# Message passing and experts on one core: x2 in a ring stored per tile, second transposes one tile later, second one-hots on ScalarE

**Profiler page.** The page is one execution under the profiler, slowest core; times in us unless marked ns, Lnnn a source line. Parts: engine busy times, 40 slices in busy tenths (PEclk is TensorE's granted clock), DMA queues, the critical chain, the costliest instruction groups (busy, mean ns, idle before and its releaser), DMA issues. The chain is left out here.

```text
span 1089.8 us, 19275 instructions
## 1 busy us (share of the span) xinstructions
PE 714.1 (66%) x4059; PEld 469.5 (43%) x4060; DVE 714.3 (66%) x2014; ACT 485.7 (45%) x1030; POOL 635.3 (58%) x583
## 2 busy tenths in 40 slices
PE   4933434343443335566666288169999999999995
PEld 2621212221221213333333166037777777777773
DVE  3776849696686968876767477945555555555553
ACT  2534434453453435454545144225555454554552
POOL 6767777776776767777777442224344344344342
PEclk9965555555555555555555599579999999999998
DMA  8877787786877768766766376732222222222210
GB/s 252 286 238 240 225 290 223 280 282 202 307 236 257 275 208 306 267 223 214 235 220 214 116 252 198 278 141 42 35 35 42 41 37 44 44 39 44 38 15 1
DMA packets 80161, 188.68 MB, mean 173 GB/s; under 512 B 14283, under 2 KB 44962, under 8 KB 77790
## 3 DMA queue, kind: packets, MB, share of 16 engines
q1 hardware_dynamic: 45772, 114.00, 29.3%
q0 software_dynamic: 32272, 71.54, 25.5%
q10 hardware_dynamic: 2050, 2.49, 0.7%
HBM read 105.30 MB, written 84.57 MB: 174 GB/s over the span
## 5 line engine op out<-in xcount | busy, mean ns | idle before, releaser
L617 POOL DMA_INDIRECT arena<-h_rows,arena x383 | 412.5, 1077 | 139.1 <-issue 83.3
L1020 DVE SCALAR_TENSOR_TENSOR arena<-arena 128x256 f32<-128x256 f32 x416 | 198.6, 477 | 127.8 <-ACT arena L760 92.3
L760 ACT ACTIVATE arena<-arena 128x256 f32<-128x256 f32 x416 | 189.7, 499 | 125.6 <-DMA arena<-h_rows,arena 124.0
L1436 POOL DMA_INDIRECT xs<-ffn_in,q_tok x56 | 58.5, 1045 | 188.3 <-ACT xs L1519 187.1
L1613 PE MATMUL ps<-arena,xs 128*128 x1344 | 156.1, 273 | 2.2 <-DVE xs L1551 2.2
L1589 PE MATMUL ps<-arena,xs 128*128 x672 | 155.6, 382 | 0.9 <-DVE xs L1532 0.9
L1613 PEld LDWEIGHTS ps<-arena,xs 128*128 128x128 f16 x1344 | 130.1, 98 | 31.9 <-issue 7.3
L1551 DVE SCALAR_TENSOR_TENSOR xs<-ps,sh,xs 128x512 f16<-128x512 f32 x112 | 78.9, 746 | 86.8 <-ACT xs L1512 86.8
L1503 ACT ACTIVATE xs<-xs 128x512 f32<-128x512 f32 x112 | 70.6, 630 | 101.5 <-DVE xs L1542 100.0
L1031 DVE TENSOR_SCALAR arena<-arena 128x128 bf16<-128x128 bf16 x416 | 111.4, 268 | 0.0
L1443 POOL DMA_INDIRECT out_dram<-xs,q_tok x56 | 88.6, 1583 | 32.9 <-ACT xs L1519 17.0
(11 more groups left out here) (250 smaller groups left out, 1055.0 us busy)
## 6 DMA issues: line engine op xcount, KB each, us to landing
running_max<-arena SPq DMA_DIRECT2D x104, 512.0 KB
arena<-in_L_ffn_W_dram SPq DMA_DIRECT2D x16, 1024.0 KB, 6.7
w_parts<-arena SPq DMA_DIRECT2D x8, 1024.0 KB, 10.4
arena<-h_rows,arena POOLq DMA_INDIRECT x383, 3.8
arena<-w_parts SPq DMA_DIRECT2D x5, 1024.0 KB, 7.3
arena<-in_L_ffn_b_dram SPq DMA_DIRECT2D x1, 4096.0 KB, 15.5
early_columns<-arena SPq DMA_DIRECT2D x4, 896.0 KB, 5.0
ffn_in<-arena SPq DMA_DIRECT2D x1, 3300.0 KB, 11.7
```

The source lines that it names most:

```text
L617: pool.indirect_dma_start(gath[:, s, :], None, h_dram, bass.IndirectOffsetOnAxis(index, 0), bounds_check=last_h, oob_is_err=False)\
L760: act.activation(run[:, k, s, :], gath[:, s, :], ACT.Copy, scale=col(w_e, g * G + s)).then_inc(s_scaled, 1)
L1020: dve.scalar_tensor_tensor(out=run[:, k, s, :], in0=before, scalar=col(flag, g * G + s), in1=run[:, k, s, :], op0=ALU.add, op1=ALU.max).th ...
```

**Starting point.**

- time, median of 3 runs: 1091.74 us (1090.23 to 1095.61)
- profiled execution: 1091.55 us, span 1089.8 us
- neighbour stage: about 617 to 673 us
- queues built: 692.9 to 712.2 us
- first gather of the experts: 713.96 us

**Computes.**

```python
# xn = layernorm(x)
h = relu(xn @ W_pool.T + b_pool)
m = h[src] * edge_weight                            # 53125 rows of 256
neigh = segment_max(m, dst)                         # 3125 rows
x1 = x + xn @ W_self.T + b_self + neigh @ W_neigh.T + b_neigh
x2 = layernorm(x1)
logits = x2 @ Wg + bg                               # 8 experts
top_w, top_i = top_k(logits, 2); top_w = softmax(top_w)
w_dense = sum(one_hot(top_i, 8) * top_w[..., None], axis=1)
for e in range(8):                                  # hidden width 1024
    out += w_dense[:, e:e+1] * (gelu(x2 @ W1[e] + b1[e]) @ W2[e] + b2[e])
return x1 + out
```

**Modification.** x2 no longer stands whole: it goes through a ring of four tiles, and each tile is stored on the SyncE queue as soon as it is normalized. The 8 weights per token are stored by themselves, 32 bytes per row. b1 is loaded expert by expert, five of the eight in the pipeline. TensorE's second transposes come one tile later, and VectorE's operations on two tiles are interleaved. The distances for the second row one-hots are made by ScalarE, one tile at a time with Abs, in the place of one GpSimd subtraction per half. The token buffers of the experts' stage move to another place, and GpSimd clears them ahead of that stage.

```diff
...
@@ -189,6 +186,7 @@
         at[0] = ARENA - (MIDDLE + LATE) * KH * D
         ng = carve([NG, D])
         x2T = carve([2, KD, P])
+        x2_ring = carve([XR, D])
         st2 = carve([NT, 6])
         mean_var2 = carve([NT, 2])
         rstd2 = carve([NT])
@@ -210,6 +208,7 @@
         nowhere = carve([NT])
         half_i = carve([2, 2, NT], I32)
         half_h = carve([2, 2, NT], F16)
+        low_second = carve([NT])
         code_h = carve([NT + 1], F16)
         w12 = carve([2, NT])
         assert at[0] <= ARENA - 4 * D
@@ -392,15 +391,15 @@
         s_nst, s_var2, s_std2, s_rstd2 = (sem("statistics2_taken"), sem("variances2_ready"), sem("deviations2_ready"),
                                           sem("rstd2_ready"))
         s_x2 = sem("x2_ready")
-        s_x2p, s_x2T, s_x2s = sem("x2_transposed"), sem("x2T_ready"), sem("x2_stored")
+        s_x2p, s_x2T, s_x2s = sem("x2_transposed"), sem("x2T_ready"), sems("x2_stored", XR)
         s_gu = sem("gate_product")
         s_r = sem("routing_vector_chain")
         s_dif, s_th, s_wd = sem("top2_difference"), sem("tanh_ready"), sem("dense_weights_ready")
         s_mem, s_rk = sem("members_ready"), sem("ranks_ready")
         s_hf, s_or = sem("slot_halves_ready"), sem("second_row_one_hots_ready")
-        s_ds, s_da = sem("row_distances_ready"), sem("row_distances_absolute")
+        s_da, s_tok0 = sem("row_distances_ready"), sem("token_buffers_cleared")
         s_z, s_oq, s_qd = sem("queue_constants_ready"), sem("queue_one_hots_ready"), sem("queues_complete")
-        s_w = sem("expert_inputs_loaded")
+        s_w, s_wds = sem("expert_inputs_loaded"), sem("dense_weights_stored")
         qr = [0]
         out_v = out[0:(NT - 1) * P, :].rearrange("(t p) d -> p t d", p=P)
 
@@ -411,11 +410,12 @@
         xs_flat = xs[:, :, :].rearrange("p t d -> p (t d)")
         ROWS = NT * P
         oh_row = xs_flat[:, 0:ROWS].bitcast(F16).rearrange("p (c t j) -> p c t j", c=2, t=NT)
-        distance = xs_flat[:, ROWS + NT * MOE_TILES:ROWS + NT * MOE_TILES + ROWS // 2].bitcast(F16)\
-            .rearrange("p (t j) -> p t j", t=NT)
+        TG_AT = ROWS + NT * MOE_TILES + 8
+        tg = xs_flat[:, TG_AT:TG_AT + RING * XW].rearrange("p (u d) -> p u d", d=XW)
         oh_col = xs_flat[:, ROWS:ROWS + NT * MOE_TILES].bitcast(F16).rearrange("p (c t j) -> p c t j", c=2, t=NT)
         W2_EVERY = 4
-        W_LOADS = EARLY + 3
+        W_LOADS = EARLY + 2 + NEXP
+        B1_DURING = tuple(range(5, NT, 4))
         TG, TR, TT, TQ = 2, 3, 1, 0
 
         FIRST, LAST = 0, NEXP - 1
@@ -531,6 +531,14 @@
                     sp.wait_ge(s_rst[k], 16 * PARTS * (GROUPS // 2))
                 sp.wait_ge(s_w2s, 16 * NEXP)
 
+                def keep_x2(n):
+                    sp.wait_ge(s_x2, n + 1)
+                    sp.dma_start(tile_of(x2_v, n)[:, 0:D], x2_ring[:, n % XR, :]).then_inc(s_x2s[n % XR], 16)
+
+                def load_b1(e):
+                    sp.dma_start(b1_s[:, e, :], b1[e:e + 1, :].rearrange("e h -> (e h)").partition_broadcast(P))\
+                      .then_inc(s_w, 16)
+                sp.wait_ge(s_js, 16)
                 for n in range(NT):
                     sp.wait_ge(s_x1, n + 1)
                     if n < NT - 1:
@@ -544,14 +552,21 @@
                     if n % W2_EVERY == W2_EVERY - 1 and e < EARLY:
                         sp.dma_start(w2_p[:, e:e + 1], w2_split[e:e + 1].rearrange("e p k -> p e k"))\
                           .then_inc(s_w, 16)
+                    if n in B1_DURING:
+                        load_b1(B1_DURING.index(n))
+                    if n:
+                        keep_x2(n - 1)
+                keep_x2(NT - 1)
+                for e in range(len(B1_DURING), NEXP):
+                    load_b1(e)
                 sp.wait_ge(s_wd, 1)
-                sp.dma_start(x2_v, x2_all).then_inc(s_x2s, 16)
+                sp.dma_start(x2_v[:, :, D:XW], cand).then_inc(s_wds, 16)
                 sp.wait_ge(s_hf, 1)
+                sp.wait_ge(s_wds, 16)
                 sp.dma_start(w2_p[:, EARLY:NEXP - LATE], w2_split[EARLY:NEXP - LATE].rearrange("e p k -> p e k"))\
                   .then_inc(s_w, 16)
-                sp.wait_ge(s_x2s, 16)
-                sp.dma_start(b1_s.rearrange("p e h -> p (e h)"),
-                             b1.rearrange("e h -> (e h)").partition_broadcast(P)).then_inc(s_w, 16)
+                for r in range(XR):
+                    sp.wait_ge(s_x2s[r], 16 * len(range(r, NT, XR)))
                 sp.wait_ge(s_x1s, 16 * NT)
 
             @block.gpsimd
@@ -650,13 +665,8 @@
                                             bounds_check=last_row, oob_is_err=False).then_inc(s_ng[n % NG], 16)
                 pool.iota(iota_h[:, :], [[1, P]], base=0, channel_multiplier=0,
                           allow_small_or_imprecise_dtypes=True).then_inc(s_z, 1)
-                pool.wait_ge(s_z, 1)
                 pool.wait_ge(s_x1s, 16 * NT)
-                pool.wait_ge(s_hf, 1)
-                for a, b in HALVES:
-                    each = [P, b - a, P]
-                    pool.tensor_tensor(distance[:, a:b, :], half_h[:, 0, 1, a:b].unsqueeze(2).to_broadcast(each),
-                                       iota_h[:, :].unsqueeze(1).to_broadcast(each), ALU.subtract).then_inc(s_ds, 1)
+                pool.memset(tg[:, :, :], 0.0).then_inc(s_tok0, 1)
 
             @block.scalar
             def _(act):
@@ -789,20 +799,25 @@
                     act.activation(x2T[:, n % 2, :, :].rearrange("p c t -> p (c t)"), ps[:, n % 2, 0:D],
                                    ACT.Copy).then_inc(s_x2T, 1)
                 evac_n(0)
-                for n in range(NT + 1):
-                    if n:
+                for n in range(NT + 2):
+                    if 1 <= n <= NT:
                         deviation(n - 1)
                     if n + 1 < NT:
                         evac_n(n + 1)
-                    if n:
-                        evac_x2(n - 1)
+                    if n >= 2:
+                        evac_x2(n - 2)
                 act.wait_ge(s_dif, 1)
                 act.activation(th, th, ACT.Tanh, scale=0.5).then_inc(s_th, 1)
+                act.wait_ge(s_z, 1)
+                act.wait_ge(s_x1s, 16 * NT)
+                act.wait_ge(s_hf, 1)
                 for h, (a, b) in enumerate(HALVES):
-                    act.wait_ge(s_ds, h + 1)
-                    act.activation(distance[:, a:b, :], distance[:, a:b, :], ACT.Abs).then_inc(s_da, 1)
+                    for n in range(a, b):
+                        last = act.activation(oh_row[:, 1, n, :], iota_h[:, :], ACT.Abs, scale=-1.0,
+                                              bias=low_second[:, n:n + 1])
+                    last.then_inc(s_da, 1)
                     act.wait_ge(s_da, h + 1)
-                    act.activation(oh_row[:, 1, a:b, :], distance[:, a:b, :], ACT.Relu, scale=-1.0,
+                    act.activation(oh_row[:, 1, a:b, :], oh_row[:, 1, a:b, :], ACT.Relu, scale=-1.0,
                                    bias=ones[:, 0:1]).then_inc(s_or, 1)
 
             @block.vector
@@ -1096,22 +1111,34 @@
 
                 def norm(n):
                     dve.wait_ge(s_rstd2, n + 1)
-                    dve.tensor_scalar(x2_all[:, n, 0:D], xs[:, n, 0:D], mean_var2[:, n, 0:1], rstd2[:, n:n + 1],
+                    if n >= XR:
+                        dve.wait_ge(s_x2p, n - XR + 1)
+                        dve.wait_ge(s_x2s[n % XR], 16 * (n // XR))
+                    dve.tensor_scalar(x2_ring[:, n % XR, :], xs[:, n, 0:D], mean_var2[:, n, 0:1], rstd2[:, n:n + 1],
                                       ALU.subtract, ALU.mult).then_inc(s_x2, 1)
 
                 def add(n):
                     dve.wait_ge(s_ny, n + 1)
                     dve.tensor_tensor(xs[:, n, 0:D], xs[:, n, 0:D], ps[:, 4 + n % 2, 0:D], ALU.add).then_inc(s_x1, 1)
+
+                def statistics2(n):
                     dve.wait_ge(s_x1, n + 1)
                     dve.bn_stats(st2[:, n, :], xs[:, n, 0:D]).then_inc(s_nst, 1)
+
+                def join2(n):
                     dve.wait_ge(s_nst, n + 1)
                     dve.bn_aggr(mean_var2[:, n, :], st2[:, n, :]).then_inc(s_var2, 1)
                 for n in range(NT + 1):
+                    if n < NT:
+                        add(n)
                     if n:
                         invert(n - 1)
+                    if n < NT:
+                        statistics2(n)
+                    if n:
                         norm(n - 1)
                     if n < NT:
-                        add(n)
+                        join2(n)
                 link = linker(dve, s=s_r, count=qr)
                 ok = valid[:, 0:NT]
                 link(dve.tensor_scalar(nowhere, ok, -NOWHERE, NOWHERE, ALU.mult, ALU.add))
@@ -1148,7 +1175,7 @@
                 link(dve.tensor_scalar(w12[:, 1, :], th, 0.5, 0.5, ALU.mult, ALU.add))
                 link(dve.tensor_scalar(w12[:, 0, :], w12[:, 1, :], -1.0, 1.0, ALU.mult, ALU.add))
```

(25 more changed lines are left out.)

**Outcome.** Faster: a run takes 0.7% less time than it did.

The changed kernel takes 1085.82 us (median of 6 runs, 1083.09 to 1087.96) against 1093.38 us for the kernel before (median of 6 runs, 1090.23 to 1097.79): a ratio of 0.993, 95% interval 0.9905 to 0.9955, or 7.6 us.

The account below looks back on a forecast made before the run. The kernel was taken as one chain of stages, with the neighbour pipeline and the queue build touched. Pipeline 0.7, queue build - 4.7, memset - 1.2 sum to -5.2 us: 1086.5 us, range 1082 to 1091.5 us.

Parts of the forecast that it names:

- GpSimd slows VectorE: Queue build: GpSimd's subtraction (7.76 us) slows VectorE's column one-hots, 6.94 against 1.73 us; without it VectorE saves 5.2 us.
- ScalarE's row operations: Queue build: 25 rows at 0.3 us, with Relu 10.8 us against VectorE's 10.3 us, so 0.5 us is given back.
- The pipeline's gain: Neighbour pipeline: later second transposes and interleaved VectorE operations remove TensorE's wait for the norm, 0.1 us x 24, minus 2.4 us.
- The price on DMA: Neighbour pipeline: x2 stores and b1 loads add 0.35 us of DMA per tile to 1.6; 2.5 us of new stalls.
- The drain: End of the neighbour pipeline: it grows by an inversion and a norm, plus 0.6 us.
- The cleared token buffers: Token buffers' memset, 0.98 us, and its 0.27 us of wait leave the path: minus 1.2 us.
- The 32-byte pieces: Weights' store in 3,200 pieces, from 687 to about 705 us, should just fit; over 20 us was a slower-side risk.
- The stores and loads that left the queue build: Big stores and loads that leave the queue build were not waited for; no gain was counted for them.

**Why the time came out as predicted, though steps of it were wrong.**

The prediction was 1086.5 us and the measurement 1085.82 us. The forecast took 5.2 us off the 1091.7 us that the kernel before had shown; measured beside the changed kernel it had 1093.38 us, so the gain was 7.6 us.

The main cause of the 7.6 us is the queue build, from the slot halves to the queues' token numbers, which fell from 19.29 to 13.97 us because GpSimd no longer works beside VectorE. With a GpSimd subtraction that nobody reads put into the changed kernel, the build took 19.30 us and the kernel only 0.998 of the time before, in the place of 0.993. The rest comes from the neighbour pipeline, where half or more of a larger gain was spent again on DMA.

That the time came out within 1 us is in part luck, as the misses cancel. Against the forecast the profiled execution gave 3.0 us more in the pipeline and behind it (2.3 us gained, 0.7 us lost forecast), 0.6 us more in the queue build and 1.1 us ahead of the pipeline; it gave 0.6 us less by the cleared buffers and lost 2.9 us in the experts.

- **GpSimd slows VectorE: right.** The forecast read from 6.94 us beside the subtraction and 1.73 us without it that VectorE would save 5.2 us; the build lost 5.32 us. The mechanism shows in the spans of the kernel before too: VectorE's two one-hots took 3.6 and 3.3 us, where they take 0.85 us now, and ended at 698.2 and 701.5 us, 0.9 and 0.7 us after GpSimd's two subtractions had ended (697.3 and 700.8 us). The Trainium skill, page "SBUF — State Buffer", section "Who interferes with whom", says that a VectorE instruction with two inputs in SBUF contends with a GpSimd instruction that reads SBUF, that the ports they share are an exclusive lock, and that the order of issue decides which one waits. The trace agrees: each one-hot ends about one undisturbed duration after a subtraction.
- **ScalarE's row operations: right in size, wrong in effect.** They were taken at 0.3 us each and took 3.61 us for 12. The forecast gave 0.5 us back because ScalarE's chain ends later. It did end later (700.33 against 699.71 us for VectorE's one-hots), but VectorE still had the table of experts to make until 702.13 us, so nothing was given back.
- **The pipeline's gain: mis-sized.** The forecast took TensorE's own work as 1.95 us of 2.05 us per tile and a gain of 2.4 us. Undisturbed tiles came to 1.70 us, and TensorE shows no wait in them: the modelled ends of the matmuls (1.03 us) overstate the work, since the next operation starts 0.86 us after the product when its data are there (632.64 to 633.50 us). With the new order alone, put into the kernel before, the 24 tiles from the first to the 25th neighbour product took 44.56 us and not 50.70 us, a gain of 6.1 us, and the kernel 0.9954 of the time before.
- **The price on DMA: right in kind, mis-sized.** New stalls were put at 2.5 us. With the ring's stores and b1's loads the same order took 47.72 us, and 50.73 us in the kernel with the unread subtraction, whose pipeline is the same code, so 3.2 to 6.2 us came back. The DMA engines went from 0.77 to 0.96 busy. The forecast's DMA time per tile, 1.6 and 0.35 us, was nearly right: 1.63 us became 1.91 us. What it missed is that this is more than the 1.70 us that TensorE needs, so that DMA takes over as the limit. With the five 1 MB loads of W2 moved out of the pipeline (1.58 us of DMA per tile) the 24 tiles took 45.18 us and the kernel 0.9872 of the time before; with the ring's stores on a queue of their own they took 50.58 us. Full engines are the cause, and not the order of one queue. A rival beside it was not tried: a ring store landed 6.8 us after its issue in the median, which is as long as the four tiles of 1.70 us after which its buffer is needed again, so a deeper ring might take off part of the waits. At 1.91 us of DMA per tile the 24 tiles would still take 45.8 us, an estimate. Gain and price were both too small in the forecast (2.4 and 2.5 us), and their difference was 3.0 us in the profiled execution and nothing in the other.
- **The drain: right number, wrong reason.** Plus 0.6 us was forecast for one more inversion and norm ahead of the routing; from the 25th product to the slot halves 0.67 us more was measured (17.99 to 18.66 us). But with the new order alone this stretch took 17.90 us, so the order costs nothing there. In the changed kernel VectorE's last norms waited 0.9 us in it for stores of the ring; with b1 moved behind the pipeline they waited 1.34 and 0.36 us, and the stretch took 19.98 us.
- **The cleared token buffers: mis-sized.** 1.2 us were forecast for the memset and the wait behind it. The first gather came 1.22 us after the token numbers and not 1.80 us, a gain of 0.58 us: the memset had started 0.55 us after them, but without it the gather did not start at that point. What holds it for the other 0.7 us is not shown.
- **The 32-byte pieces: harmless.** The store of the 8 weights per token, 3,200 pieces, was given up to 18 us. It was issued at 684.01 us and landed 3.8 us later.
- **The stores and loads that left the queue build: not waited for before, but in the way of a shorter build.** With ScalarE's one-hots alone put into the kernel before, the build took 13.97 us, yet the kernel gained 3.6 us and not 5.3: the first tokens arrived 5.81 us after their gather was started, and not 2.84 us, as the 4 MB load of b1 was still running. Loading b1 ahead of the queue build is what lets the shorter build reach the experts: 3.0 us. It need not lie in the pipeline for that, as with all of b1 right behind the pipeline the distance was 2.87 us.
- **Not forecast: the experts took 2.94 us longer.** Their instructions are the same; the granted clock is not (below).

**What to carry to other kernels.**

Before an operation is moved to GpSimd as a free engine, compare VectorE's duration for the same shape with and without it: here 7.8 us of GpSimd work cost VectorE 5.3 us. A shorter latency chain only pays as far as the DMA engines allow it, so compare the DMA work per tile with the new period (here 1.91 us with 1.70 us). Where it is the larger, move transfers that have slack into a later, idle stage, and bring forward only those that a later stage collides with; putting them on another queue did not help here. A part of a change that wins little alone can be what another part needs, as b1's earlier load was for the first gather.

**What the runs showed of the hardware.**

The experts' stage starts with the same instructions in all kernels here, but TensorE's clock rose at different distances from them. After 30 us and more in which TensorE did little, the granted clock is 0.50, 1.2 GHz. It rose to 1.00, 2.4 GHz, 5.8 us after the first transposes before the change and 8.8 us after it; over the eight kernels profiled it was 4.8 to 8.9 us (read from the granted clock of stretches of 1 us), and the first product of the experts' second matrix came 11.04 us after the first transposes at the earliest rise and 13.1 to 13.2 us after them at the three latest. The first 20 us of the stage, before and after (columns as above):

```profile
716.86:736.86 20.00, 17.52 (x100) 10.54 (x101) 8.95 (x15) 7.34 (x15) 4.36 (x4) 0.86 0.25 81
```

```profile
707.52:727.52 20.00, 17.51 (x89) 10.14 (x90) 7.79 (x14) 6.68 (x13) 3.81 (x4) 0.78 0.26 81
```

At the end TensorE pauses for 2.2 us in both kernels ahead of the last product. Before, the granted clock stayed at 1.00 through it and behind it; after, it was 0.50 in the 2 us from 1068 us. The last product took 2.81 us before,

```profile
1075.97 2.81 PE L1613 MATMUL ps<-arena,xs 128*128 x24 [2.22 <-DVE xs L1551]
```

and in the changed kernel

```profile
1067.93 4.41 PE L1639 MATMUL ps<-arena,xs 128*128 x24 [2.23 <-DVE xs L1577]
```

Of the eight kernels profiled, six had 2.81 us there, one 4.05 us and one 4.41 us, after the same pause. The first product of the experts' second matrix came 11.99 us after the first transposes before (716.86 to 728.85 us) and 13.21 us after them in the changed kernel (707.52 to 720.73 us). These 1.2 us and the 1.6 us at the end make up nearly all of the 2.94 us. They are not all that can vary: with the ring's stores on ScalarE's queue the experts took 375.60 us with a last product of 2.81 us. A stage of equal instructions thus took 372.9 to 375.9 us in these profiles, about as much scatter as this change's pipeline gained.
